# One gather in 112 fetched row by row by SyncE in a two-layer graph network

**Profile.** One profiled execution on the slowest core, in us unless ns is written; L12 is line 12 of the kernel. 1 busy time (PEld: TensorE's weight loads), 2 busy tenths in 40 slices (PEclk: granted clock), 3 DMA queues, 4 the chain that ended last, 5 costly groups with the idle time before them and its releaser, 6 DMA issues.

```text
span 8400.8 us, 80139 instructions
## 1 busy us (share of the span) xinstructions
PE 5341.3 (64%) x15268; PEld 2661.3 (32%) x15268; DVE 3573.5 (43%) x4599; ACT 1780.7 (21%) x2876; POOL 6224.8 (74%) x6572
## 2 busy tenths in 40 slices
PE   6777777777777777777435555555555555555551
PEld 4333333333333333333212222222222222222220
DVE  5555555555555555555623333333333333333333
ACT  2111111111111111111112222222222222222220
POOL 2777777777777777777777777777777777777776
PEclk9655555555555555555555555555555555555555
DMA  2333333333333333333112222222222222222221
GB/s 79 92 92 92 92 92 92 92 92 92 92 92 92 92 92 92 92 92 92 52 54 79 79 79 79 79 79 79 79 79 79 79 79 79 79 79 79 79 79 51
DMA packets 475777, 695.67 MB, mean 83 GB/s; under 512 B 141072, under 2 KB 142764, under 8 KB 475504
## 3 DMA queue, kind: packets, MB, share of 16 engines
q1 hardware_dynamic: 265390, 480.09, 16.8%
q0 software_dynamic: 209792, 215.25, 12.3%
q10 hardware_dynamic: 578, 0.13, 0.0%
HBM read 373.74 MB, written 321.17 MB: 83 GB/s over the span
## 4 chain that ended last, share of the span: by engine, by line
POOL 60%; issue 26%; DMA 5%; PE 5%; DVE 3%; POOLq 1%; ACT 0%; SPq 0%; DVEq 0%; ACTq 0%
POOL got_sb L390 58%; DMA got_sb<-node_table,idx_sb 5%; PE psum L613 3%; POOL agg_sb L418 1%; POOL first_rows L411 1%; PE psum L593 0%; POOLq L198 0%; DVE idx_sb L856 0%; PE psum L582 0%; PE psum L609 0%; POOL agg_sb L403 0%; DVE psum L792 0%; DVE h_sb L789 0%; DVE psum L785 0%; DVE h_sb L796 0%
## 5 line engine op out<-in xcount | busy, mean ns | idle before, releaser
L390 POOL DMA_INDIRECT got_sb<-node_table,idx_sb x6256 | 5916.1, 946 | 2041.4 <-issue 1853.7
L613 PE MATMUL psum<-ident,got_sb 128*128 128x128 f32 x3128 | 871.1, 434 | 2037.6 <-DMA got_sb<-node_table,idx_sb 2037.6
L613 PEld LDWEIGHTS psum<-ident,got_sb 128*128 128x128 f32 x3128 | 560.3, 217 | 2714.7 <-issue 1378.0
L638 PE MATMUL psum<-hid_sb,W2e_sb 128*128 128x512 f32 x782 | 810.6, 1140 | 603.6 <-DVE hid_sb L799 603.6
L996 DVE TENSOR_TENSOR_SCAN first_sb<-psum,first_sb,eT_sb 128x512 f32<-128x512 f32 x390 | 500.2, 1283 | 1040.1 <-ACT eT_sb L541 1040.1
L613 PE MATMUL psum<-ident,run_sb 128*128 128x128 f32 x3128 | 829.6, 421 | 2.1 <-DVE run_sb L1015 2.1
L1003 DVE TENSOR_TENSOR hid_sb<-first_sb,psum 128x512 f32<-128x512 f32 x391 | 268.8, 688 | 1314.8 <-PE psum L613 1314.8
L634 PE MATMUL psum<-attr_sb,W1e_sb 64*128 64x512 f32 x782 | 808.9, 1136 | 4.9 <-DMA attr_sb<-in_attr_streams 4.9
L736 PE MATMUL psum<-act_sb,W_sb 128*128 128x512 f32 x782 | 748.7, 1061 | 0.1
L484 ACT ACTIVATE rows_sb<-psum 128x512 f32<-128x512 f32 x782 | 459.9, 588 | 1274.3 <-PE psum L613 1274.3
L547 ACT ACTIVATE act_sb<-hid_sb 128x512 f32<-128x512 f32 x391 | 246.0, 629 | 2141.8 <-DVE hid_sb L1003 2141.8
(11 more groups left out here) (141 smaller groups left out, 3834.6 us busy)
## 6 DMA issues: line engine op xcount, KB each, us to landing
scan_rows<-rows_sb SPq DMA_DIRECT2D x782, 256.0 KB, 2.1
got_sb<-node_table,idx_sb POOLq DMA_INDIRECT x6256, 2.4
first_rows<-zeros SPq DMA_DIRECT2D x391, 256.0 KB, 2.1
first_sb<-first_rows SPq DMA_DIRECT2D x391, 256.0 KB, 2.6
attr_sb<-in_attr_streams SPq DMA_DIRECT2D x391, 128.0 KB, 2.6
seg_sb<-same_row SPq DMA_DIRECT2D x1564, 1.0 KB
node_table<-agg_sb SPq DMA_DIRECT2D x10, 560.0 KB
agg_sb<-scan_rows,last_idx POOLq DMA_INDIRECT x200, 2.4
```

The source lines that it names most:

```text
L390: pool.indirect_dma_start(got_sb[k][:, (2 * j + s) * D:(2 * j + s + 1) * D], None, table, bass.IndirectOffsetOnAxis(ap=idx_sb[k][:, s * J ...
L613: last = pe.transpose(bank[b][:, j * P:(j + 1) * P], rows(j), ident[:, :])
L638: pe.matmul(bank[1][:, :], W2e_sb[:, :], hid_sb[:, :], start=True, stop=True).then_inc(e_mm, 1)
```

**Timings so far.**

- time, median of 3 runs: 8385.85 us (8384.97 to 8386.38)
- profiled execution: 8402.75 us, span 8400.8 us
- busy PE / VectorE / ACT / GpSimd: 5341.3 (64%) / 3573.5 (43%) / 1780.7 (21%) / 6224.8 us (74%)
- chain that ended last: GpSimd 60%, issue 26%, DMA 5%, PE 5%, VectorE 3%
- hardware queue of SyncE: 265,390 packets, 480.09 MB
- software queue of GpSimd: 209,792 packets, 215.25 MB

**Reference program.**

```python
# layer 0
h = relu(layernorm(x)); x_t = mlp2(h); e_t = mlp2(edge_attr)
agg = segment_sum(x_t[src] * e_t * dp_scale, dst)
x = x + layernorm_affine(h + agg * res_w)
# layer 1
h = relu(layernorm(x))
m = relu(concat([h[dst], h[src] - h[dst]]) @ W1 + b1) @ W2 + b2
x = x + where_finite(segment_max(m, dst))
```

**Change tried.** In each group of 14 tiles, the last gather of the last tile (one of 112) is no longer issued by GpSimd. SyncE fetches its 128 rows instead: it reads the row numbers into registers and issues one transfer of 256 bytes for each, about ten behind each tile's store. This is done in 27 groups of each layer; the 13 tiles that remain are gathered as before. The rows land in a buffer of their own, where the other half of that 128-column block is gathered too. GpSimd's and PE's loops turn once per 14 tiles, and so does that of SyncE. The zero fill is issued by ACT, and the two streams' flags come by one transfer.

```diff
+GT = 14
+SP_SPLIT = (0, 10, 20, 30, 39, 49, 59, 69, 79, 89, 98, 108, 118, 128)
...
+        def groups(eng, body, first=0):
+            for q in range(first, GT):
+                body(q, q // 2, q % 2, 0, q)
+            with eng.Fori(1, GR) as i:
+                for q in range(GT):
+                    body(i * GT + q, i * (GT // 2) + q // 2, q % 2, i, q)
+            for q in range(ST - GR * GT):
+                body(GR * GT + q, GR * (GT // 2) + q // 2, q % 2, GR, q, GR * GT + q == ST - 1)
...
+            def fetch_rows(table, landed, g, part):
+                lo, hi = SP_SPLIT[part], SP_SPLIT[part + 1]
+                at = bass.at_runtime_partition(row_idx[0:1, lo:hi], g)
+                _, rows = nc.values_load_multi_w_load_instructions(
+                    at, engines=[mybir.EngineType.SP], min_val=0, max_val=N - 1,
+                    skip_runtime_bounds_check_because="the source of an edge is a row of the node table")
+                for n, row in enumerate(rows):
+                    p = lo + n
+                    sp.dma_start(side_sb[p:p + 1, D:2 * D], table[bass.ds(row, 1), :]).then_inc(landed[p // 32], 16)
...
+                with sp.Fori(1, GR - 1) as i:
+                    for q in range(GT):
+                        t, u = i * GT + q, i * (GT // 2) + q // 2
+                        load(t + 2, u + 1, q % 2)
+                        store(t, u, q % 2)
+                        if q < GT - 2:
+                            rows(i, q + 1)
+                        if q == GT - 1:
+                            rows(i + 1, 0)
...
-                for s in range(2):
-                    sp.dma_start(seg_sb[k][s:s + 1, :], same_row[bass.ds(t * SC + s * SEAM, SC)].rearrange("(a n) -> a n", a=1)).then_inc(seg_in[k], 16)
+                sp.dma_start(seg_sb[k][0:2, :], both_streams(t)).then_inc(seg_in[k], 16)
...
-                sp.dma_start(tile_rows(first_rows, t), zeros[:, :]).then_inc(zeroed, 16)
...
                 for j in range(J):
                     for s in range(2):
+                        to = got_sb[k][:, (2 * j + s) * D:(2 * j + s + 1) * D]
+                        if q == GT - 1 and j == J - 1:
+                            if s == 1:
+                                continue
+                            to = side_sb[:, 0:D]
                         pool.indirect_dma_start(
-                            got_sb[k][:, (2 * j + s) * D:(2 * j + s + 1) * D], None, table,
+                            to, None, table,
...
+            def zero_fill(t):
+                act.dma_start(tile_rows(first_rows, t), zeros[:, :]).then_inc(zeroed, 16)
...
+            def wait_rows(landed, side, k, g, q):
+                pe.wait_ge(landed[k], got_count(g, q))
+                if q == GT - 1:
+                    for part in side:
+                        pe.wait_ge(part, g * (32 * 16) + 32 * 16)
```

**Estimate beforehand.** GpSimd's gathers were taken to set the pace of both edge passes: 8385.85 us less 67 for 54 gathers plus 2 for longer loops gave 8320 us, with a range of 8305 to 8440 us.

**Effect.** The edit cost 0.67% of the run time.

The changed kernel took 8442.59 us (8438.19 to 8446.56, 4 runs) against 8386.11 us before: a ratio of 1.0067, with a 95% interval of 1.0055 to 1.0079. It is 56 us slower; 8320 us had been forecast.

The account below looks back on a forecast made before the run.

Parts of the forecast that it names:

- The saving itself: GpSimd in both edge passes: 54 gathers fewer at 1.25 us each, 67 us saved, all on the path.
- Longer loops: Longer loop bodies may cost a little at each of 52 turns, 2 us allowed in all.
- ACT's 391 issues: On ACT: its 391 issues fall into its idle time, with no cost added.
- SyncE's room: SyncE's queue: 0.5 to 0.65 us a row, 5 to 6.5 us for ten, a turn of about 8 us in 10.
- The rival that was priced: At 1.0 us a row SyncE needs 155 us a group against 140: about 9,190 us; any slower outcome had chance 0.27.
- Late rows: PE at each group's end: rows land late, so the last transposes may start 2 to 3 us late.
- The claim about GpSimd: GpSimd fills the other buffer while the group's last transposes are late, so it should not feel that.

**Why the prediction was wrong.**

**The main cause.** Leaving one gather in 112 out of GpSimd's stream brought 48 stops of about 1.8 us on GpSimd, 85 us, more than the 54 gathers saved (67 us). With the gather left out and no row fetched at all, the kernel took 8403.9 us against 8386 us, and its trace had the same 48 stops; with all gathers issued in the same long loops, it took 8386.0 us and had none. The other 38 us are 124 gathers that grew from 0.94 to as much as 1.46 us, most of them since attribute loads waited in SyncE's queue behind the rows. With the loads issued ahead of the rows, the change as a whole took 8407.7 us instead of 8442.6 us, and 36 long gathers were left.

**The saving itself.** The prediction had 54 x 1.25 = 67 us, all on the path, because GpSimd sets the pace. GpSimd does set it: between the stops its gathers still start 1.25 us apart, and with the descriptor scratch at 16,384 bytes, where the stops shrank to 22 us, the kernel without rows took 8345.9 us, 40 us less than with all gathers in the same loops. What failed is the tacit step that a gather taken out leaves the others as they are: the sum has nothing for stops (85 us) or longer gathers (38 us). Nothing in the trace of the kernel before shows a stop.

**Longer loops.** The prediction allowed 2 us in all for loops that turn once in 14 tiles. They cost nothing measurable: with the longer loops, the zero fill on ACT and the joined flags, and nothing else of the change, the kernel took 8386.0 us. That ACT's 391 issues fall into idle time was right for the same reason.

**SyncE's room.** The prediction estimated 5 to 6.5 us for ten rows and a turn of 8 us in 10. Over the 297 blocks of ten in layer 0, the median is 3.0 us from the end of the issue before to the first row, in which the row numbers are read into registers (1.9 us at three of the thirteen places in a group), and 4.0 us for the ten issues: 7.0 us, 0.70 us a row. That is a little above the estimate and below the 0.9 us that would have filled the queue, and a turn of some 8 us was right: SyncE had 1.9 us of ten left at 221 turns between 1000 and 3500 us. The rival that was priced, a SyncE that cannot keep up and a time of 9,190 us, did not come about.

**What the order in the queue did.** The prediction set SyncE's work against its idle time, but not against the moment at which each load is needed. The next attribute load stood behind ten rows. PE's wait for attributes went from 4.9 to 318 us, and with it VectorE's leaky step (0.69 us, L864 of the changed kernel), which comes behind PE's work on the attributes, moved to and fro against the gathers. Between 170 and 4040 us, every one of the 121 long gathers starts while that step runs. The Trainium skill, in SBUF — State Buffer, section Who interferes with whom, says that a VectorE instruction with two inputs in SBUF contends with a GpSimd instruction that reads SBUF. The trace agrees: L864 reads its tile twice, the gather reads its indices, and a gather that starts 0.1 us into the 0.69 us of L864 takes 1.41 us in the mean, one that starts 0.4 us into it 1.12 us.

**Late rows.** The prediction had the group's last transposes start 2 to 3 us late, and GpSimd not feel it. PE waited 74.8 us for rows in the 27 tiles of layer 0, 2.8 us each, and 154.3 us in those of layer 1, 5.7 us each: the size holds in layer 0 only, and there it is hardly more than the 2.6 us that PE waited for gathered data in every tile before. The claim about GpSimd held as far as tested: with PE's wait put one tile later, where it waits for no row any more, long gathers stayed (131 of them, 8437.8 us, against 124 and 8426.5 us with the wait in its place, all gathers issued in both).

**What stays open.** Why a group with 111 gathers makes GpSimd stop, and why with 32,768 bytes of scratch once in 16 tiles and with 16,384 bytes once a group, is not settled. With either size every stop ends some 3 us (2.8 to 3.35) after the first gather of its tile has started; it is shorter where the third gather is held and not the second. That looks like a wait for something which that first gather sets off, but no run tests it. Shown is what it is not: the longer loops (8386.0 us with all gathers), SyncE's rows, the side buffer (8403.7 us with the half block in its usual place), or an uneven scratch by itself (8387.0 us with 32,640 bytes and all gathers). Nor is it instruction fetches: with no row fetched, no instruction packet moved between 400 and 3800 us, where 21 of the stops lie. The change with both remedies, loads ahead of rows and the smaller scratch, was not tried.

**What to carry to other kernels.**

Before work is taken off a limiting engine piece by piece, look at what its even beat holds in place: here no stop came while a group had all its gathers, and 85 us of stops when it had one less. When small transfers are added to a queue that has idle time, put the loads that others wait for ahead of them: here that kept VectorE's two-input instruction mostly clear of the gathers' starts and was worth 35 us. A share of idle time says nothing about who waits behind whom. And when an engine shows new idle time with no releaser, measure the part of the change alone before blaming its neighbour: here the missing gather, not the added rows, was the larger loss.

**What the runs showed of the hardware.**

- GpSimd's stream of gathers can stop for 1.8 us in the mean once in some 127 gathers, with no releaser that the trace names, when a loop turn has 111 gathers and not 112. The size of the descriptor scratch changes the place and length of the stops: 85 us in all with 32,768 bytes, 22 us with 16,384. With either size a stop ends 2.8 to 3.35 us after the first gather of its tile.
- A gather that starts while VectorE runs its 0.69 us instruction with two SBUF inputs takes up to 1.46 us instead of 0.94. The 302 gathers that were under way when it began take 0.95 us at most, and the instruction itself takes 0.69 us in the median with or without a gather under way.
- Reading ten row numbers into registers and issuing ten one-row transfers took SyncE 3.0 + 4.0 us.
